# LSTM cell products moved from GpSimd to VectorE, into gaps of the Sturm sweeps

### What does this kernel compute?

```python
def _lstm_last(Wih, Whh, bih, bhh, xs):
    def step(carry, x_t):
        h, c = carry
        g = x_t @ Wih.T + h @ Whh.T + bih + bhh
        i, f, gg, o = jnp.split(g, 4, axis=-1)
        c = sigmoid(f) * c + sigmoid(i) * tanh(gg)
        h = sigmoid(o) * tanh(c)
        return ((h, c), None)
    ...
# layer 0
h = relu(einsum('ts,bsh->bth', adj, x @ Wg0 + bg0))
h = relu(einsum('ts,bsh->bth', adj, h @ Wg1 + bg1))
for p in range(1, 5):
    nw = T // p
    wins = h[:, :nw * p, :].reshape(B * nw, p, H)
    last = _lstm_last(Wih[p - 1], Whh[p - 1], bih[p - 1], bhh[p - 1], wins)
    h = h.at[:, arange(nw) * p + (p - 1), :].set(last.reshape(B, nw, H))
# layer 1
_, U = jnp.linalg.eigh(L_norm)
```

### Which lines change?

VectorE takes over all 64 elementwise LSTM instructions, with the same operands, as a generator that is advanced by one instruction at a time. The sweeps get, for each segment, the slots after which it is advanced; four more of these instructions stand in the two waits of the comparison. Within a stage both lanes' c come before both lanes' h. The loop over the two narrowing sweeps is unrolled, and TensorE does the comparison before stage 4 and not before stage 1.

```diff
-        CMP_BEFORE = 1
+        CMP_BEFORE = 4
...
-            muls = 0
-
-            def hidden(q, p, s, nw, ng, L):
-                pool.wait_ge(tanh_done, LANES * q + L + 1)
...
-                    if s == 0:
-                        pool.tensor_tensor(c, gi, gg, ALU.mult).then_inc(c_done, 1)
-                    else:
-                        pool.tensor_tensor(gi, gi, gg, ALU.mult).then_inc(c_mul, 1)
-                        pool.tensor_tensor(c, gf, c, ALU.mult).then_inc(c_mul, 1)
-                        muls += 2
-                        pool.wait_ge(c_mul, muls)
-                        pool.tensor_tensor(c, c, gi, ALU.add).then_inc(c_done, 1)
-                    if L > 0:
-                        hidden(q, p, s, nw, ng, L - 1)
-                hidden(q, p, s, nw, ng, LANES - 1)
...
+            def recurrence():
+
+                muls = 0
+                for q, (p, s, nw, ng, n0) in enumerate(stages):
+                    w = GB * nw
+                    for L in lanes:
+                        c = cell[L][:, 0:w]
+                        gi, gg, gf = (gates[L][:, k, 0:w] for k in range(3))
+                        v.wait_ge(gate_read, n0 + L * ng + 2)
+                        if s == 0:
+                            v.tensor_tensor(c, gi, gg, ALU.mult).then_inc(c_done, 1)
+                            yield
+                            continue
+                        v.tensor_tensor(gi, gi, gg, ALU.mult).then_inc(c_mul, 1)
+                        yield
+                        v.wait_ge(gate_read, n0 + L * ng + 3)
+                        v.tensor_tensor(c, gf, c, ALU.mult).then_inc(c_mul, 1)
+                        yield
+                        muls += 2
+                        v.wait_ge(c_mul, muls)
+                        v.tensor_tensor(c, c, gi, ALU.add).then_inc(c_done, 1)
+                        yield
+                    for L in lanes:
...
+                        v.wait_ge(tanh_done, LANES * q + L + 1)
+                        v.tensor_tensor(dst, o, tc, ALU.mult).then_inc(h_done, 1)
+                        yield
+
+            lstm = recurrence()
...
-            def sweep():
+            def sweep(lstm_slots):
...
+                        if slot in lstm_slots[s_]:
+                            next(lstm)
...
-            link = sweep()
+            link = sweep(((12,), (4, 5, 11), (4, 5, 11, 12), (7, 8, 9, 10, 11, 12, 13, 14)))
...
             v.tensor_scalar(gam[:, :], iota_f[:, :], cnt[:, 0:1], None, ALU.is_ge).then_inc(cmp_ready, 1)
+            next(lstm)
+            next(lstm)
             v.wait_ge(cmp_summed, 1)
             step(v.tensor_scalar(onehot[:, :], bank[3][:, 0:N], -1.0, iota_p[:, :], ALU.add, ALU.is_equal))
             v.sem_inc(cmp_ready, 1)
+            next(lstm)
+            next(lstm)
             v.wait_ge(cmp_summed, 2)
...
-            with v.Fori(0, SWEEPS):
+            EARLY, LATE = (4, 5, 6, 7), (11, 12, 13, 14)
+            for slots in ((LATE, EARLY, EARLY + LATE, (7, 8, 13, 14)), (EARLY + LATE, LATE, EARLY, (4, 5, 6, 7, 9, 10, 12, 14))):
...
-                inner = sweep()
+                inner = sweep(slots)
...
+            assert next(lstm, None) is None
```

More of the change, by code:

```diff
@@ L31 @@
 REFINE = 2
-SWEEPS = 2
 LN_EPS = 1e-5
@@ L419, in _ @@
                 pool.tensor_tensor(norm2[:, :], sumsq4[:, :], half_col[:, :], ALU.pow).then_inc(norm_done, 1)
-            muls = 0
-            def hidden(q, p, s, nw, ng, L):
-                pool.wait_ge(tanh_done, LANES * q + L + 1)
-                o, tc = gates[L][:, ng - 1, 0:GB * nw], tanhc[L][:, 0:GB * nw]
-                if s < p - 1:
-                    dst = hprev[L][:, 0:GB * nw]
-                else:
[L430 to L438, removed]
-                    if s == 0:
-                        pool.tensor_tensor(c, gi, gg, ALU.mult).then_inc(c_done, 1)
-                    else:
-                        pool.tensor_tensor(gi, gi, gg, ALU.mult).then_inc(c_mul, 1)
-                        pool.tensor_tensor(c, gf, c, ALU.mult).then_inc(c_mul, 1)
-                        muls += 2
-                        pool.wait_ge(c_mul, muls)
-                        pool.tensor_tensor(c, c, gi, ALU.add).then_inc(c_done, 1)
-                    if L > 0:
-                        hidden(q, p, s, nw, ng, L - 1)
-                hidden(q, p, s, nw, ng, LANES - 1)
             def root(i, L):
@@ L897, in _ @@
             step(v.tensor_scalar(shifts[:, :], steps_f[:, :], FIRST_STEP, es[:, 3:4], ALU.mult, ALU.add))
+            def recurrence():
[20 more added lines that the diff above has]
+                    for L in lanes:
+                        o, tc = gates[L][:, ng - 1, 0:w], tanhc[L][:, 0:w]
+                        if s < p - 1:
+                            dst = hprev[L][:, 0:w]
+                        else:
+                            dst = windows(p, L, s)
+                            o, tc = (a.rearrange("p (b w) -> p b w", w=nw) for a in (o, tc))
+                        v.wait_ge(tanh_done, LANES * q + L + 1)
+                        v.tensor_tensor(dst, o, tc, ALU.mult).then_inc(h_done, 1)
+                        yield
+            lstm = recurrence()
             class Link:
```

### What does the profiler show before the change?

One profiled execution on the slowest core, in us unless ns is written; L12 is line 12 of the kernel. 1 busy time (PEld: TensorE's weight loads), 2 busy tenths in 40 slices (PEclk: granted clock), 3 DMA queues, 4 the chain that ended last, 5 costly groups with the idle time before them and its releaser, 6 DMA issues.

```text
span 486.2 us, 6399 instructions; the slowest of 8 cores (483.6 to 486.2 us)
## 1 busy us (share of the span) xinstructions
PE 235.9 (49%) x964; PEld 183.0 (38%) x964; DVE 435.7 (90%) x3219; ACT 157.3 (32%) x725; POOL 130.6 (27%) x231
## 2 busy tenths in 40 slices
PE   3345555565544444443333336038979400368883
PEld 1233343344323323332222222036868300256873
DVE  5999999999999999999999999979989999984466
ACT  1344433443434333323232325005554300004233
POOL 5222222222222222222222314005555400012301
PEclk9999999999999999999999999558889855559997
DMA  7400000000000000000000000000000000000001
GB/s 188 106 2 1 0 2 1 1 1 0 1 3 1 1 1 1 1 1 2 1 1 1 1 1 0 1 0 1 2 0 1 1 0 1 0 1 1 0 1 44
DMA packets 5149, 4.48 MB, mean 9 GB/s; under 512 B 466, under 2 KB 4084, under 8 KB 5108
## 3 DMA queue, kind: packets, MB, share of 16 engines
q1 hardware_dynamic: 5108, 4.08, 3.2%
HBM read 3.56 MB, written 0.52 MB: 8 GB/s over the span
## 4 chain that ended last, share of the span: by engine, by line
DVE 73%; POOL 10%; PE 7%; issue 5%; ACT 3%; POOLq 0%; DVEq 0%; ACTq 0%
POOL norm L419 9%; DVE xrow L856 6%; DVE terms L998 5%; DVE hc L832 5%; DVE junk_v L849 5%; DVE polys L1003 4%; DVE hc L847 4%; DVE BQ L790 4%; DVE hc L841 3%; ACT junk_a L293 3%; DVE BQ L794 2%; DVE zt L818 2%; PE bank L657 2%; DVE upd L853 2%; DVE cmpb L1021 2%
## 5 line engine op out<-in xcount | busy, mean ns | idle before, releaser
L566 PE MATMUL bank<-BQ,prod 128*128 128x127 f32 (+62 forms) x252 | 87.0, 442 | 154.4 <-DVE zt L818 154.4
L566 PEld LDWEIGHTS bank<-BQ,prod 128*128 128x128 f32 x252 | 63.2, 311 | 182.8 <-DVE zt L818 181.7
L419 POOL TENSOR_TENSOR norm<-sumsq,half_col 128x1 f32<-128x1 f32 x126 | 72.7, 577 | 206.8 <-ACT junk_a L293 112.0
L295 ACT ACTIVATE junk_t<-xrow 128x126 f32<-128x126 f32 (+62 forms) x126 | 31.2, 247 | 79.3 <-DVE xrow L856 79.1
L599 PE MATMUL bank<-hid,WihT 128*128 128x128 f32 (+3 forms) x144 | 44.0, 469 | 7.4 <-POOL hid L432 5.7
L293 ACT ACTIVATE junk_a<-xrow 128x127 f32<-128x127 f32 (+62 forms) x63 | 17.8, 283 | 81.0 <-DVE xrow L856 79.9
L326 ACT ACTIVATE gates<-bank,b_col 128x128 f32<-128x128 f32 (+3 forms) x72 | 26.4, 426 | 46.8 <-PE bank L599 29.6
L599 PEld LDWEIGHTS bank<-hid,WihT 128*128 128x128 f32 x144 | 32.0, 240 | 15.8 <-POOL hid L432 6.4
L832 DVE SCALAR_TENSOR_TENSOR hc<-norm,hc,sumsq 128x1 f32<-128x1 f32 x126 | 27.7, 220 | 9.7 <-POOL norm L419 0.9
L794 DVE SCALAR_TENSOR_TENSOR BQ<-xrow,upd,BQ 128x127 f32<-128x127 f32 (+62 forms) x126 | 35.3, 280 | 0.0
L856 DVE SCALAR_TENSOR_TENSOR xrow<-xrow,hc,bank 128x127 f32<-128x127 f32 (+62 forms) x126 | 35.2, 280 | 0.0
(11 more groups left out here) (377 smaller groups left out, 677.7 us busy)
## 6 DMA issues: line engine op xcount, KB each, us to landing
xs<-in_x SPq DMA_DIRECT2D x2, 256.0 KB, 4.1
out<-wnat SPq DMA_DIRECT2D x4, 128.0 KB, 1.9
W_sb<-in_L_gnn_W SPq DMA_DIRECT2D x1, 192.0 KB, 2.9
Wqkv_sb<-in_L_gnn_Wqkv SPq DMA_DIRECT2D x1, 192.0 KB, 2.6
Wg_sb<-in_L_gnn_Wg SPq DMA_DIRECT2D x2, 64.0 KB
W_sb<-in_L_gnn_W SPq DMA_DIRECT2D x2, 64.0 KB, 2.7
adj_sb<-in_adj SPq DMA_DIRECT2D x1, 64.0 KB, 1.9
Wo_sb<-in_L_gnn_Wo SPq DMA_DIRECT2D x1, 64.0 KB, 2.6
```

The source lines that it names most:

```text
L295: act.activation(junk_t[:, q + 1:N], xrow[k % 2][:, q + 1:N], ACT.Square, accum_out=tail[:, :])
L419: pool.tensor_tensor(norm2[:, :], sumsq4[:, :], half_col[:, :], ALU.pow).then_inc(norm_done, 1)
L566: pe.matmul(bank_y[k % 2][:, q:N], prod[:, z:z + 1].broadcast_to([N, N]), BQ[:, 0, q:N], start=True, stop=True)\
```

### How long did it take before?

| | us |
|---|---|
| time, median of 3 runs | 491.04 (490.78 to 491.09) |
| the profiled execution's own time | 487.89 |
| span of its slowest core | 486.2 |
| VectorE (DVE) busy | 435.7 (90%), 3219 instructions |
| GpSimd (POOL) busy | 130.6 (27%), 231 instructions |
| ScalarE (ACT) busy | 157.3 (32%) |
| TensorE (PE) busy | 235.9 (49%) |

### What did the forecast say?

VectorE was taken to bound the kernel where the change acts, its sweeps running without real idle time. Removed and added terms, -22.3 + 10, made about -12.5 us, hence 478.5 us, range 474.5 to 483.

### Faster or slower?

The edit saved 2.1% of the run time.

The changed kernel took 480.89 us (median, 479.35 to 481.06) against 490.91 beside it: a ratio of 0.9785 (95% interval 0.9774 to 0.9797), 10.0 us less.

What follows compares the result with a forecast made beforehand.

Steps and rivals of the forecast that it cites:

- GpSimd's products removed: In the three sweeps: VectorE instructions are no longer stretched while GpSimd multiplies, saving 21 to 22 us.
- Loop unrolled: At the two narrowing sweeps: unrolling their loop saves about 0.8 us.
- Products in gaps: In the sweeps' gaps on VectorE: the added LSTM products of 128 to 512 columns cost 8.5 us in sum.
- Waits in gaps: Inside VectorE's gaps: waits for gates or tanh cost 1.5 us, mostly in the second stage of p = 2.
- Gates too late: In the sweeps: gates come after their gaps, VectorE waits about 1.2 us for each of 18 lanes, 499 us; slower 0.03.

### Why was the prediction right in direction and range, and 2.4 us too low?

The main cause of the 10 us is that VectorE's two-input instructions are no longer held up while GpSimd multiplies. The three sweeps took 90.3 us before; with GpSimd's products cut to one column they took 68.4, so 21.9 us were lost to them. Doing the products itself costs VectorE 11.2 us of this again: the sweeps of the changed kernel take 79.6 us. With GpSimd multiplying beside the changed kernel, on data that no engine waits for, the sweeps grew from 79.6 to 99.9 us and the time from 480.9 to 499.1. Unrolling the loop over the two narrowing sweeps alone brought only 1.0 us.

The terms of the forecast, one by one; they add up to 12.3 us, which the prediction rounded to 12.5:

- **GpSimd's products removed: right.** 21 to 22 us of stretching was forecast from one stretched instruction and the lengths of the sweeps; 21.9 was measured. The Trainium skill's page "SBUF — State Buffer", in the section "Who interferes with whom", says that a VectorE instruction with two SBUF inputs contends with a GpSimd instruction that reads SBUF; this case's traces agree, with 1.14 us under a product and 0.19 without one.
- **Loop unrolled: right.** 0.8 us was forecast; the turn from the second to the third sweep is 0.6 us shorter, and the stretch behind the third sweep 0.2.
- **Products in gaps: slightly mis-sized.** 8.5 us was forecast. The sweeps after are 79.56 - 68.35 = 11.2 us longer than those with one-column products, of which 1.9 are waits for gates, so the products in them (60 of the 64; four stand in the comparison) cost 9.3. A 512-column product adds 0.50 us to the gap it fills and a 128-column one 0.08, 0.2 us less than the 0.69 and 0.28 that the instructions themselves show, since the gap takes 0.25 us when it is empty.
- **Waits in gaps: size nearly right, place wrong.** 1.5 us was forecast, mostly in the second stage of p = 2 (windows of two rows); 1.9 was measured on the slowest core, 0.8 on the one with the shortest span, and that stage has 0.35 of the 1.9. The largest, 1.27 us, stands in the second stage of p = 3. That stage's matmuls now come directly behind the comparison: TensorE began them at 326.26 us, and its granted clock from 322 to 330 us was 0.50, the 1.2 GHz level. That this clock makes the wait is not shown: core 5, at a mean of 0.67 there, waited 1.5 us at this place, and core 0, at 0.59, 0.9.
- **Gates too late, the way to a slower kernel: not taken, but near.** It was priced at a wait of about 1.2 us for each of 18 lanes of stages, 499 us in all. With only three gaps between a stage's last h and the next stage's first product the waits were 10.0 us instead of 1.9, and the time was 486.97 us.

In and between the sweeps the forecast nearly came out: from the start of the first to the start of the next part the slowest cores of the two profiles gained 97.14 - 85.55 = 11.6 us, the median core 12.6. So of the 2.4 us that the forecast was too low about 0.9 lie there (12.5 against 11.6), in the products and the waits above; the rest, 11.6 against the 10.0 that were timed, lies outside these terms. The profiled spans of the slowest cores differ by less, 486.2 - 477.5 = 8.7 us, because of the code behind the sweeps, which the change does not touch. From the end of the sweeps to the end of the span core 4 took 93.9 us before, and core 1 took 96.7 after. The profiles show TensorE's mean granted clock there. From the views by stretch of time, in this order: before, core 4; after, core 1; after, core 4; and the kernel that is the one before with its loop unrolled, core 6 (window, us, busy time and instructions of PE, PEld, DVE, ACT, POOL, then the granted clock, DMA share and GB/s):

```profile
455.00:470.00 15.00, 12.39 (x98) 11.09 (x97) 7.79 (x32) 4.23 (x8) 3.11 (x3) 1.00 0.00 1
```
```profile
445.00:460.00 15.00, 12.95 (x87) 11.54 (x85) 7.58 (x31) 3.71 (x8) 2.02 (x2) 0.81 0.00 1
```
```profile
445.00:460.00 15.00, 12.39 (x93) 10.61 (x92) 9.59 (x36) 5.71 (x15) 2.02 (x2) 1.00 0.00 1
```
```profile
445.00:460.00 15.00, 15.00 (x105) 14.19 (x105) 8.61 (x33) 4.32 (x7) 4.53 (x4) 0.81 0.00 0
```

After, core 4 kept 1.00, the 2.4 GHz level, and its span was 471.8 us; core 1 went on at a mean of 0.81 and had 477.5. The unrolled kernel, with the LSTM still on GpSimd, also showed 0.81 there and 97.3 us from the end of the sweeps to the end. So the lower clock is not peculiar to the change. Over all cores of these three profiles the two go together without an exception: the ten cores that kept 1.00 (all eight before, cores 4 and 5 after) took 93.3 to 93.9 us behind the sweeps, the fourteen others 96.4 to 97.6.

The profile before, with 1.00 on every core, is thus not typical of its kernel: at 487.89 us that execution was 3 us faster than the timed ones. In 13 timed executions of the kernel before, the slowest core had a mean clock of 0.87 to 0.89 and a span of 488.8 to 489.4 us, about what the profiled 392.3 us to the end of the sweeps and 96.7 behind them give (489.0, an estimate). The 1.6 us between 11.6 and 10.0 are therefore rather to be looked for in the changed kernel, whose slowest cores took 477.5 us in the profiled execution and 478.7 to 479.2 in the three other timed ones. No trace of those three exists, so where they lose this, and what decides which cores have the lower clock, stays open.

### What carries over to other kernels?

An engine off the critical path is not free: ask which instructions of the critical engine overlap with it and compare their length with the same form elsewhere in the trace. Here the 64 instructions of the LSTM cost the sweeps on VectorE 21.9 us when GpSimd did them, and 9.3 us plus 1.9 of waits when VectorE did them itself in the gaps of a dependent chain. Such filling pays only if the inputs are there: leave more gaps between a result and its next use than the round trip over the other engines lasts (with three gaps left, 10.0 us of waits took 6.1 us of the gain back), and look for the waits that show in the trace. And compare the same stretch of several cores and executions before a small difference of two profiles is put down to the change: here the untouched code behind the sweeps took 93 to 98 us.

### What did the runs show of the hardware that was not expected?

The hold-up depends on the form of the VectorE instruction. In the kernel before, the counting of sign changes at the end of the second sweep overlapped with GpSimd's products, and that of the wide sweep did not (core 4: chain in order of time, then GpSimd's timeline):

```profile
319.38 2.56 DVE cmpb L1021 x16
...
357.32 2.53 DVE cmpb L1021 x16
```
```profile
357.85 0.54 POOL L442 TENSOR_TENSOR gates<-gates 128x168 f32<-128x168 f32 x1 [1.27 <-ACT gates L326]
358.35 0.54 POOL L443 TENSOR_TENSOR cell<-gates,cell 128x168 f32<-128x168 f32 x1
358.96 0.54 POOL L446 TENSOR_TENSOR cell<-cell,gates 128x168 f32<-128x168 f32 x1
```

These instructions read one tensor and were not stretched: the 16 of them took 2.53 us under GpSimd's products, 2.56 without. The two-input `polys` in the wide sweep of the same kernel took 1.14 us under a product and 0.19 without. The section "Who interferes with whom" of the Trainium skill's page "SBUF — State Buffer" says that a VectorE instruction with at most one SBUF input (outside the two-port modes) does not contend; these rows agree.

Doing a product was cheaper for VectorE than having it done: the four 512-column products that GpSimd did during the wide sweep stretched it by 26.86 - 22.77 = 4.1 us (22.77 is the wide sweep with these products cut to one column), 1.0 us each, and in the changed kernel such a product costs 0.50 us in a gap.
